# One of four PSUM copies moved from ScalarE to VectorE in a quantised attention, and the copies' element type changed

## The chip, the cores and the metric

The kernel runs on one core of a Trainium2 chip. The metric is the device time of one execution in microseconds; lower is better. A time is given as the median of several runs of the same program on the same chip.

## The reference, cut to what matters

The program is one layer of a perceiver: a quantised cross attention from 512 query rows to 8192 context rows, a causal self attention, and a gated feed-forward with 4-bit weights. Only the cross attention's core is touched. Per head (16 heads of 64) it is:

```python
q, k = _fq_sym(q, axis=-1), _fq_sym(k, axis=-1)       # rounded to 127 levels a row
v = _fq_sym(v, axis=2)                                 # 127 levels a column
attn = jnp.einsum('bhqd,bhkd->bhqk', q, k)             # 512 x 8192 scores a head
attn = jax.nn.softmax(attn.astype(jnp.float32), axis=-1)
attn = _fq_unsigned(attn, axis=-1)                     # rounded to 255 levels a row
out = jnp.einsum('bhqk,bhkd->bhqd', attn, v)
```

Since a row's maximum becomes 255, the rounded probabilities are the integers round(255 exp(s - max)), and the kernel holds them as 16-bit integers.

## The kernel before

`attend_quantised` works through 64 **slots**, one for each of 16 heads times 4 tiles of 128 queries. A slot covers 8192 keys in eight chunks of 1024. The engines run the slots as a software pipeline, in program order, and synchronise by counting semaphores. In slot n, TensorE and VectorE step through **positions** c = 0 to 7:

- TensorE, `scores` (L1388): two matmuls of 128x512 into one of two PSUM score buffers, two positions ahead of the step at which they are named; it waits until the copy of two chunks before has emptied the buffer.
- VectorE, `copy` (L1508): takes a chunk of 1024 scores from PSUM to SBUF (`at_sc`) and keeps its maximum. At c = 5 the eight maxima are those of the next slot: `find_max` (L1513) and `make_bias` (L1520) turn them into the bias of the exponential.
- ScalarE, `exps` (L1598): once the bias is there, two exponentials of 4096 elements each, in place, output as 16-bit integers.
- The first half of the probabilities is transposed by DMA (L1286, issued by SyncE into `at_probt_dma`), the second half by TensorE in **quarters** k = 0 to 3 of 1024 keys: `turns` (L1399) makes eight 128x128 transposes into one of two PSUM banks (`turn`, quarters 0 and 2 in bank 0, quarters 1 and 3 in bank 1). `turned_out` (L1605) on ScalarE copies a quarter from PSUM to SBUF (`at_probt`), read and written as 32-bit integers, 512 a row.
- TensorE, `sums` (L1408) multiplies a copied quarter with the values, `dma_sums` (L1420) the half that came by DMA.
- GpSimd scales and rounds the next head's values (L1346 to L1352) and moves finished heads out (L1358). VectorE's `output` (L1535) divides a finished head by its row sums.

What TensorE does beside the scores is written out by hand in `finish_slot`: in slot n it finishes the probabilities of slot n - 1 (called g). Before the change the places are: c = 0 `turns(g, 0)` and the sums of quarter 2 of g - 1, c = 1 `turns(g, 1)` and the sums of quarter 3 of g - 1, c = 2 first half of the DMA sums, c = 4 `turns(g, 2)`, c = 5 `turns(g, 3)`, c = 6 sums of quarters 0 and 1, c = 7 second half of the DMA sums. ScalarE's order in a slot is: first exponential, quarters 0 and 1 of the slot before, second exponential, quarters 2 and 3. The chunks are taken in the order 2, 3, 6, 7, 4, 0, 1, 5; the copy at c = 5 overwrites chunk 5, where the probabilities of quarters 2 and 3 lay, so it waits for `turns(g, 3)`.

Of the kernel before, what the change touches and what calls it, by code (L numbers as in the profile page):

```python
# [15 lines left out]
ACT = mybir.ActivationFunctionType  # L16
# [8 lines left out]
T = B * S // P  # L25
# [1183 lines left out]
def attend_quantised(chip, q_t, exp_scale, heads, v_scale, col, twice, o, ident32, ident16, x_d, x, stores, panels):  # L1209
# [24 lines left out]
    v_step, filled, copied = chip.sem("at_v_steps"), chip.sem("at_filled"), chip.sem("at_copied")  # L1234
    bias_ready, bias_step, exp_done = chip.sem("at_bias_ready"), chip.sem("at_bias_steps"), chip.sem("at_exp")
    dma_turned = [chip.sem(f"at_dma_turned{j}") for j in range(2)]
    turned, out_s = chip.sem("at_turned"), chip.sem("at_out_scalar")
    summed, dma_summed = chip.sem("at_summed"), chip.sem("at_dma_summed")
    dma_begun, magic_set = chip.sem("at_dma_begun"), chip.sem("at_magic_set")
    inv_step, o_taken, o_moved = chip.sem("at_inv_steps"), chip.sem("at_o_taken"), chip.sem("at_o_moved")  # L1240

    COPIED0, EXP0, TURNED0, DMA0, OUT0, SUMMED0, DSUM0, INV0, TAKEN0, MOVED0 = 2, 4, 8, 16, 2, 4, 2, 4, 2, 2
    with ExitStack() as ctx:
        magic = chip.sb(ctx, "at_magic", [P, 1], F32)
        v_room = twice[:].rearrange("p t h c d -> p (t h c d)").rearrange("p (j k d) -> p j k d", j=2, d=HD)
# [125 lines left out]
        @block.tensor  # L1373
        def _(pe):
            for j in range(2):
                pe.sem_inc(dma_turned[j], DMA0)
            pe.sem_inc(turned, TURNED0)
            pe.sem_inc(summed, SUMMED0)
            pe.sem_inc(dma_summed, DSUM0)

            def scores(h, n, pos):

                n, c = n % SLOTS, ORDER[pos]
                j, t = n // T, n % T
                pe.wait_ge(copied, COPIED0 + h * CH + pos - 1)
                for b in range(SC // HALF):
                    cols = slice(c * SC + b * HALF, c * SC + (b + 1) * HALF)
                    last = nc.tensor.matmul(score[pos % 2][:, b * HALF:(b + 1) * HALF], q_pair[j][:, t * P:(t + 1) * P],  # L1388
                                            kt[j][:, cols], start=True, stop=True)
                last.then_inc(filled, 1)  # L1390

            def turns(g, n, k):

                if k == 0:
                    pe.wait_ge(exp_done, EXP0 + 2 * g + 2)
                pe.wait_ge(out_s, OUT0 + 4 * g + k - 1)
                for b in range(GB):
                    at = k * SC + b * P
                    last = nc.tensor.transpose(turn[BANK[k]][:, b, :], prob[n % 2][1][:, at:at + P].bitcast(F16),  # L1399
                                               ident16[:])  # L1400
                last.then_inc(turned, 1)

            def sums(g, n, k):
                pe.wait_ge(out_s, OUT0 + 4 * g + k + 1)
                if k == 0 and n % T == 0:
                    pe.wait_ge(v_quantised, 2 * (g // T) + 2)
                for b in range(GB):
                    last = nc.tensor.matmul(outp[n // T][:, n % T, :], probt[k][:, b, :], v_int[n // T][:, EC // P + k * GB + b, :],  # L1408
                                            start=False, stop=(k == 3 and b == GB - 1))
                last.then_inc(summed, 1)  # L1410

            def dma_sums(i, g, n, half):
                if half == 0:
                    if n % T == 0:
                        head = 2 * i + n // T
                        pe.wait_ge(v_quantised, 2 * head + 1)
                        pe.wait_ge(o_taken, TAKEN0 + head + 1 - 2)
                    pe.wait_ge(dma_turned[n % 2], DMA0 + 16 * (i * (SLOTS // 2) + n // 2 + 1))
                for b in range(half * 2 * GB, (half + 1) * 2 * GB):
                    last = nc.tensor.matmul(outp[n // T][:, n % T, :], probt_dma[n % 2][:, b, :], v_int[n // T][:, b, :],  # L1420
                                            start=(b == 0), stop=False)
                if half == 1:
                    last.then_inc(dma_summed, 1)

            def inputs_ready(i, n):

                if n % T == 0:
                    k, j = n // SLOTS, (n % SLOTS) // T
                    pe.wait_ge(kt_loaded[j], (i + k) * 64 + (96, 64)[j])
                    pe.wait_ge(q_ready, 4 * (i + k) + 2 * j + 2)  # L1430

            def finish_slot(i, n, c):

                ii, m = (i, n - 1) if n else (i - 1, SLOTS - 1)
                g = i * SLOTS + n - 1
                if c == 0:
                    turns(g, m, 0)
                    if g:
                        sums(g - 1, (m - 1) % SLOTS, 2)
                elif c == 1:  # L1440
                    turns(g, m, 1)
                    if g:
                        sums(g - 1, (m - 1) % SLOTS, 3)
                elif c == 2:
                    dma_sums(ii, g, m, 0)
                elif c == 4:
                    turns(g, m, 2)
                elif c == 5:
                    turns(g, m, 3)
                elif c == 6:  # L1450
                    sums(g, m, 0)
                    sums(g, m, 1)
                elif c == 7:
                    dma_sums(ii, g, m, 1)

            def body(i, first, last):
                for n in range(SLOTS):
                    for c in range(CH):
                        ahead, pos = (n + 1, c + AHEAD) if c + AHEAD < CH else (n + 2, c + AHEAD - CH)
                        if not (last and ahead >= SLOTS):  # L1460
                            if pos == 0:
                                inputs_ready(i, ahead)
                            scores(i * SLOTS + ahead, ahead, pos)
                        if not (first and n == 0):
                            finish_slot(i, n, c)

            inputs_ready(0, 0)
            for c in range(CH + AHEAD):
                scores(c // CH, c // CH, c % CH)
                if c == 1:  # L1470
                    for k in range(KD):
                        last = nc.tensor.transpose(spread[1][:, k * P:(k + 1) * P], vmax[:, k * P:(k + 1) * P],
                                                   ident32[:])
                    last.then_inc(vs_turned, 1)
                if c == 3:
                    pe.wait_ge(vs_reduced, 1)
                    for q in range(2):
                        for k in range(KD):
                            last = nc.tensor.transpose(spread[q][:, k * P:(k + 1) * P],
                                                       col[:, q, k:k + 1].to_broadcast((P, P)), ident32[:])  # L1480
                        last.then_inc(vs_spread, 1)
            pe.wait_ge(scales_ready, 2)
            for i in range(PAIRS):
                body(i, i == 0, i == PAIRS - 1)
            for c in range(CH):
                finish_slot(PAIRS, 0, c)
            sums(HEADS * T - 1, SLOTS - 1, 2)
            sums(HEADS * T - 1, SLOTS - 1, 3)

        @block.vector  # L1490
        def _(dve):
# [24 lines left out]
            def make_bias(h, n):  # L1516
# [3 lines left out]
                nc.vector.tensor_scalar(bias[n % 2][:], neg_max[n % 2][:], qs_pair[j][:, t:t + 1], LN_TOP,  # L1520
                                        ALU.mult, ALU.add).then_inc(bias_ready, 1)

            def total_sum(head, j):
                dve.wait_ge(exp_done, EXP0 + 2 * T * (head + 1))
                nc.vector.tensor_reduce(total[j][:], part_sum[j][:], AX.X, ALU.add).then_inc(inv_step, 1)
# [12 lines left out]
            def body(i, first, last):  # L1538
                for n in range(SLOTS):
                    g = i * SLOTS + n  # L1540
                    for c in range(CH):
                        ahead, pos = (n + 1, c + AHEAD) if c + AHEAD < CH else (n + 2, c + AHEAD - CH)
                        if not (last and ahead >= SLOTS):
                            copy(i, ahead, pos)
                        done = None if n % T > 1 or first and n < 2 else 2 * i - 1 + n // T
                        j = (n // T + 1) % 2
                        if done is not None and n % T == 0 and c == 5:
                            total_sum(done, j)
                        if done is not None and n % T == 0 and c == 6:
                            inverse(done, j)  # L1550
                        if done is not None and n % T == 1 and c == 4:
                            output(done, j)
                        if c == 5 and not (last and ahead >= SLOTS):
                            find_max(i * SLOTS + ahead, ahead)
# [19 lines left out]
            for stored, count in stores:  # L1574
                dve.wait_ge(stored, count)
            each_pair(dve, body)
            total_sum(HEADS - 1, 1)
            inverse(HEADS - 1, 1)
            output(HEADS - 1, 1)
# [3 lines left out]
        def _(act):  # L1583
# [18 lines left out]
            def turned_out(g, k):  # L1602
                act.wait_ge(turned, TURNED0 + 4 * g + k + 1)
                act.wait_ge(summed, SUMMED0 + 4 * (g - 1) + k + 1)
                nc.scalar.activation(probt[k][:].bitcast(I32), turn[BANK[k]][:].bitcast(I32), ACT.Copy).then_inc(out_s, 1)  # L1605

            def body(i, first, last):
                for n in range(SLOTS):
                    g = i * SLOTS + n
                    exps(i, g, n, 0)  # L1610
                    if not (first and n == 0):
                        for k in range(2):
                            turned_out(g - 1, k)
                    exps(i, g, n, 1)
                    if not (first and n == 0):
                        for k in range(2, 4):
                            turned_out(g - 1, k)

            each_pair(act, body)
            for k in range(4):  # L1620
                turned_out(HEADS * T - 1, k)
            act.wait_ge(out_s, OUT0 + 4 * HEADS * T)
    chip.loads += 1


# [794 lines left out]
```

## Time and profile before

| what | value |
|---|---|
| median of 3 runs | 2667.59 us (2666.22 to 2669.35) |
| profiled execution, its own time | 2666.22 us |
| its span in the profile | 2664.4 us |
| TensorE matmul busy | 2483.9 us (93% of the span) |
| VectorE busy | 2035.2 us (76%) |
| ScalarE busy | 1093.7 us (41%) |
| GpSimd busy | 873.8 us (33%) |
| mean granted TensorE clock | 0.977 of full speed |

The stage in question is about a quarter of the span, from the first score copy at 1326.8 us to the last output of a head at 1983.5 us. Busy shares over the whole span mix stages with different limits, so the stage has to be read by itself. Busy time is the time in which at least one instruction of the engine runs; two neighbouring instructions of VectorE or ScalarE overlap a little in the records (the end of one and the start of the next), so the distance between starts is shorter than the duration.

### The profile page before, as it was taken

The page shows a single profiled execution, that of the slowest core. Times are in us where ns is not written, and L with a number is a line of the kernel's source. Part 1 is how long each engine was busy: PE and PEld are TensorE (multiplying, and loading weights), DVE is VectorE, ACT ScalarE, POOL GpSimd, SP SyncE. Part 2 cuts the span into 40 slices and gives each one's busy share as a digit, 9 for nine tenths or more (in the row PEclk, how much of TensorE's full clock was granted, in tenths as well). Part 3 has the DMA queues.
Part 4 walks back from the last instruction along what each step waited for, and adds up shares of the span by engine and source line. Part 5 has one row for each costly group of instructions (what it writes and reads, how often), then busy time and mean ns, then how long its engine had stood idle before and what let it go on. Part 6 is the DMA issues. An engine that isn't in the chain of part 4 may idle for free. (4 is left out here: it accounts for less than half of the span.)

```text
span 2664.4 us, 42948 instructions
## 1 busy us (share of the span) xinstructions
PE 2483.9 (93%) x16296; PEld 1281.4 (48%) x16296; DVE 2035.2 (76%) x2932; ACT 1093.7 (41%) x1171; POOL 873.8 (33%) x432
## 2 busy tenths in 40 slices
PE   6999999999999999999978888888869999999998
PEld 3444444444444444444445555555544458444444
DVE  7898878778777877877699999999966344666664
ACT  4222222222222222222289999999982125211101
POOL 0233222322322232232166566566541651011100
PEclk9999999999999999999999999999999985999999
DMA  6234443443453344344479989989982331000000
GB/s 261 58 88 122 126 105 92 126 117 88 110 134 104 85 126 117 97 109 126 113 198 218 223 200 214 222 201 212 222 230 83 118 79 35 1 16 16 1 4 32
DMA packets 557347, 321.57 MB, mean 121 GB/s; under 512 B 401968, under 2 KB 533296, under 8 KB 552368
## 3 DMA queue, kind: packets, MB, share of 16 engines
q1 hardware_dynamic: 557232, 319.91, 47.0%
q8 instruction: 87, 1.43, 0.2%
q14 instruction: 28, 0.23, 0.0%
HBM read 149.95 MB, written 69.21 MB: 82 GB/s over the span
## 5 line engine op out<-in xcount | busy, mean ns | idle before, releaser
L1508 DVE TENSOR_SCALAR_CACHE_REDUCE at_sc<-at_score 128x1024 f32<-128x1024 f32 x512 | 597.1, 1220 | 12.5 <-PE at_score L1388 7.9
L1598 ACT ACTIVATE at_sc<-at_sc,at_bias,at_qs 128x4096 uint16<-128x4096 f32 x128 | 486.5, 3800 | 19.1 <-DVE at_bias L1520 18.4
L881 PE MATMUL kv_vacc<-wt_stage,kv_xthi 128*128 128x512 f16 x1024 | 388.1, 379 | 1.3 <-PEq L282 1.3
L881 PE MATMUL kv_vacc<-kv_wlo,kv_xthi 128*128 128x512 f16 x1024 | 388.1, 379 | 0.0
L881 PE MATMUL kv_vacc<-wt_stage,kv_xtlo 128*128 128x512 f16 x1024 | 388.1, 379 | 0.0
L889 PE MATMUL kv_kacc<-kv_wk,q_t 128*128 128x512 f16 x1536 | 347.2, 379 | 0.0
L960 ACT ACTIVATE q_t<-q_t 128x512 f16<-128x512 f32 x128 | 77.3, 628 | 488.9 <-POOL q_t L1163 327.8
L1161 POOL TENSOR_TENSOR q_t<-kv_rows 128x512 f32<-128x512 f32 x32 | 40.9, 1279 | 690.8 <-DMA kv_rows<-in_ctx 610.2
L889 PEld LDWEIGHTS kv_kacc<-kv_wk,q_t 128*128 128x128 f16 x1536 | 150.3, 98 | 181.2
L966 ACT ACTIVATE o<-wt_stage 128x1024 f16<-128x1024 f32 x64 | 67.7, 1058 | 407.0 <-DVE wt_stage L1052 407.0
L889 PE MATMUL kv_kacc<-kv_wk,kv_xthi 128*128 128x512 f16 x768 | 228.4, 379 | 0.7 <-DVE kv_xtlo L738 0.7
L1063 DVE SCALAR_TENSOR_TENSOR wt_stage<-kv_vacc,kv_bias 128x512 f32<-128x512 f32 x128 | 87.8, 686 | 175.9 <-PE kv_vacc L881 168.8
L1388 PE MATMUL at_score<-x,at_q 128*128 128x512 f16 x512 | 157.4, 390 | 61.2 <-DVE at_sc L1508 49.0
L1033 DVE SCALAR_TENSOR_TENSOR wt_stage<-kv_kacc,wt_stage 128x512 f32<-128x512 f32 x224 | 150.9, 686 | 80.6 <-PE kv_kacc L889 77.4
L1388 PE MATMUL at_score<-wt_stage,at_q 128*128 128x512 f16 x512 | 154.8, 384 | 53.6 <-DVE at_sc L1508 45.9
L1346 POOL TENSOR_TENSOR wt_stage<-wt_stage,at_vi 128x2048 f32<-128x2048 f32 x32 | 145.5, 4546 | 126.3 <-DMA wt_stage<-values 126.3
L1399 PEld LDWEIGHTS at_turn<-ident,at_sc 128*128 128x128 f16 x2048 | 136.4, 98 | 62.5 <-ACT at_sc L1598 2.9
L1028 DVE SCALAR_TENSOR_TENSOR q_t<-q_t 128x512 f16<-128x512 f32 x128 | 158.7, 1279 | 7.0 <-ACT q_t L960 7.0
L1174 POOL TENSOR_TENSOR wt_stage<-wt_stage,kv_bias 128x1024 f32<-128x1024 f32 x32 | 87.3, 2730 | 230.0 <-DVE wt_stage L1033 230.0
L1399 PE MATMUL at_turn<-ident,at_sc 128*128 128x128 f16 x2048 | 157.1, 220 | 3.2 <-ACT at_probt L1605 3.2
L881 PEld LDWEIGHTS kv_vacc<-wt_stage,kv_xthi 128*128 128x128 f16 x1024 | 100.2, 98 | 122.2 <-issue 1.7
L881 PEld LDWEIGHTS kv_vacc<-wt_stage,kv_xtlo 128*128 128x128 f16 x1024 | 100.2, 98 | 120.8
(246 smaller groups left out, 4242.6 us busy)
## 6 DMA issues: line engine op xcount, KB each, us to landing
kv_rows<-in_ctx SPq DMA_DIRECT2D x64, 512.0 KB, 7.0
values<-wt_stage SPq DMA_DIRECT2D x32, 1024.0 KB, 6.4
keys_turned<-o SPq DMA_DIRECT2D x32, 1024.0 KB, 5.1
wt_stage<-values SPq DMA_DIRECT2D x16, 2048.0 KB, 8.8
wt_stage<-keys_turned SPq DMA_DIRECT2D x32, 512.0 KB, 5.1
x<-keys_turned SPq DMA_DIRECT2D x31, 512.0 KB, 5.1
x<-in_x SPq DMA_DIRECT2D x2, 2048.0 KB, 8.6
kv_wk<-in_wq SPq DMA_DIRECT2D x2, 2048.0 KB, 12.7
```

The costliest lines, as they stand in the source:

```text
L881: last = nc.tensor.matmul(v_acc[2 * s + c][:], a[s][:, k, :], b[:, c, k, :], start=(k == 0 and q == 0), stop=(k == KD - 1 and q == 2))
L889: last = nc.tensor.matmul(k_acc[bank][:], a[:, k, :], b[:, k, :], start=(k == 0 and q == 0), stop=(k == KH - 1 and q == 2))
L960: nc.scalar.activation(s_hi[:, n], s_rows[:, n], ACT.Copy, scale=X_SCALE).then_inc(s_hi_ready, 1)
L1028: nc.vector.scalar_tensor_tensor(out=s_lo[:, n], in0=s_rows[:, n], scalar=X_SCALE, in1=s_hi[:, n], op0=ALU.mult, op1=ALU.subtract).then_in ...
L1033: nc.vector.scalar_tensor_tensor(out=out, in0=k_acc[bank][:], scalar=UNSCALE, in1=other, op0=ALU.mult, op1=ALU.add).then_inc(k_taken, 1)
L1063: nc.vector.scalar_tensor_tensor(out=val[:, h:h + HALF // HD, s, :], in0=v_acc[2 * s + c][:].rearrange("p (h d) -> p h d", d=HD), scalar=U ...
L1174: nc.gpsimd.tensor_tensor(key[:, 0, :], key[:, 0, :], bias[:, 0:D], ALU.add)\
L1346: nc.gpsimd.tensor_tensor(v_raw[:, tiles], v_raw[:, tiles], vi_head[:].unsqueeze(1).to_broadcast((P, KVT // 2, HD)), ALU.mult).then_inc(v_ ...
L1388: last = nc.tensor.matmul(score[pos % 2][:, b * HALF:(b + 1) * HALF], q_pair[j][:, t * P:(t + 1) * P], kt[j][:, cols], start=True, stop=True)
L1399: last = nc.tensor.transpose(turn[BANK[k]][:, b, :], prob[n % 2][1][:, at:at + P].bitcast(F16), ident16[:])
L1508: nc.vector.tensor_scalar(sc[n % 2][:, c * SC:(c + 1) * SC], score[pos % 2][:], 1.0, None, ALU.mult, ALU.max, accum_out=part_max[n % 2][:, ...
L1598: nc.scalar.activation(prob[n % 2][e], sc[n % 2][:, e * EC:(e + 1) * EC], ACT.Exp, bias=bias[n % 2][:], scale=qs_pair[j][:, t:t + 1], accu ...
```

## The change

Quarter 3 is no longer copied from PSUM by ScalarE but by VectorE, in a new `turned_out` placed after the copy at c = 6, with its own semaphore `out_v`. ScalarE copies quarters 0, 1 and 2, all between the two exponentials. All these copies now read and write 16-bit unsigned integers, 1024 a row, in place of 32-bit ones, 512 a row; the bytes are the same. On TensorE the sums of quarter 2 move to c = 7 of the same slot and those of quarter 3 to c = 0 of the next. VectorE's `output` of a finished head moves from c = 4 to c = 2. The waits follow the new counts.

```diff
             def turns(g, n, k):
                 if k == 0:
                     pe.wait_ge(exp_done, EXP0 + 2 * g + 2)
-                pe.wait_ge(out_s, OUT0 + 4 * g + k - 1)
+                    pe.wait_ge(out_s, OUT0 + 3 * g)
+                elif k == 1 and g:
+                    pe.wait_ge(out_v, g)
+                elif k > 1:
+                    pe.wait_ge(out_s, OUT0 + 3 * g + k - 1)
...
             def sums(g, n, k):
-                pe.wait_ge(out_s, OUT0 + 4 * g + k + 1)
+                if k == 3:
+                    pe.wait_ge(out_v, g + 1)
+                else:
+                    pe.wait_ge(out_s, OUT0 + 3 * g + k + 1)
...
                 if c == 0:
                     turns(g, m, 0)
                     if g:
-                        sums(g - 1, (m - 1) % SLOTS, 2)
+                        sums(g - 1, (m - 1) % SLOTS, 3)
                 elif c == 1:
                     turns(g, m, 1)
-                    if g:
-                        sums(g - 1, (m - 1) % SLOTS, 3)
...
                 elif c == 7:
+                    sums(g, m, 2)
                     dma_sums(ii, g, m, 1)
...
             for c in range(CH):
                 finish_slot(PAIRS, 0, c)
-            sums(HEADS * T - 1, SLOTS - 1, 2)
             sums(HEADS * T - 1, SLOTS - 1, 3)
...
+            def turned_out(g):
+                dve.wait_ge(turned, TURNED0 + 4 * g + 4)
+                dve.wait_ge(summed, SUMMED0 + 4 * (g - 1) + 4)
+                nc.vector.tensor_copy(probt[3][:].bitcast(U16), turn[BANK[3]][:].bitcast(U16)).then_inc(out_v, 1)
...
+                        if c == 6 and not (first and n == 0):
+                            turned_out(i * SLOTS + n - 1)
...
-                        if done is not None and n % T == 1 and c == 4:
+                        if done is not None and n % T == 1 and c == 2:
                             output(done, j)
...
             each_pair(dve, body)
+            turned_out(HEADS * T - 1)
...
             def turned_out(g, k):
                 act.wait_ge(turned, TURNED0 + 4 * g + k + 1)
                 act.wait_ge(summed, SUMMED0 + 4 * (g - 1) + k + 1)
-                nc.scalar.activation(probt[k][:].bitcast(I32), turn[BANK[k]][:].bitcast(I32), ACT.Copy).then_inc(out_s, 1)
+                nc.scalar.activation(probt[k][:].bitcast(U16), turn[BANK[k]][:].bitcast(U16), ACT.Copy).then_inc(out_s, 1)
...
                     exps(i, g, n, 0)
                     if not (first and n == 0):
-                        for k in range(2):
+                        for k in range(3):
                             turned_out(g - 1, k)
                     exps(i, g, n, 1)
-                    if not (first and n == 0):
-                        for k in range(2, 4):
-                            turned_out(g - 1, k)
```

## Rows read from the trace of the kernel before

**Rows 1.** Header of the profile, and busy time of each engine over four slots.

```profile
span 2664.4 us, 42948 instructions
...
1600.99:1640.78 39.79, 32.90 (x450) 21.50 (x448) 39.17 (x76) 38.48 (x32) 25.23 (x13) 1.00 0.90 213
```

**Rows 2.** Waits from 1400 to 1900 us: in total, times, longest us.

```profile
PEld at_score L1388 <- DVE at_sc L1508: 141.1, 289, 1.0
...
ACT at_sc L1598 <- DVE at_bias L1520: 16.0, 49, 0.5
```

**Rows 3.** Timeline of VectorE: start us, duration us, instruction.

```profile
1600.78 0.21 DVE L1520 TENSOR_SCALAR at_bias<-at_nmax,at_qs 128x1 f32<-128x1 f32 x1
1601.00 1.23 DVE L1508 TENSOR_SCALAR_CACHE_REDUCE at_sc<-at_score 128x1024 f32<-128x1024 f32 x1
...
1607.87 1.22 DVE L1508 TENSOR_SCALAR_CACHE_REDUCE at_sc<-at_score 128x1024 f32<-128x1024 f32 x1
...
1609.21 1.23 DVE L1508 TENSOR_SCALAR_CACHE_REDUCE at_sc<-at_score 128x1024 f32<-128x1024 f32 x1
...
1638.78 0.42 DVE L1535 TENSOR_TENSOR at_o<-at_outp,at_inv 128x256 f32<-128x256 f32 x1
1639.12 1.22 DVE L1508 TENSOR_SCALAR_CACHE_REDUCE at_sc<-at_score 128x1024 f32<-128x1024 f32 x1
...
1640.57 0.22 DVE L1520 TENSOR_SCALAR at_bias<-at_nmax,at_qs 128x1 f32<-128x1 f32 x1
```

**Rows 4.** Timeline of ScalarE, one slot.

```profile
1601.03 3.80 ACT L1598 ACTIVATE at_sc<-at_sc,at_bias,at_qs 128x4096 uint16<-128x4096 f32 x1 [0.48 <-DVE at_bias L1520]
...
1604.83 1.06 ACT L1605 ACTIVATE at_probt<-at_turn 128x512 int32<-128x512 int32 x2
1605.78 3.80 ACT L1598 ACTIVATE at_sc<-at_sc,at_bias,at_qs 128x4096 uint16<-128x4096 f32 x1
```

**Rows 5.** Timeline of TensorE: transposes of quarters 0, 2 and 3, sums, scores.

```profile
1602.73 0.61 PE L1399 MATMUL at_turn<-ident,at_sc 128*128 128x128 f16 x8
1603.18 0.40 PE L1408 MATMUL at_outp<-q_twice,at_probt 128*128 128x64 f16 x8
1603.44 0.60 PE L1388 MATMUL at_score<-x,at_q 128*128 128x512 f16 x2
...
1607.31 0.61 PE L1399 MATMUL at_turn<-ident,at_sc 128*128 128x128 f16 x8
...
1608.45 0.61 PE L1399 MATMUL at_turn<-ident,at_sc 128*128 128x128 f16 x8
```

**Rows 6.** The bias instructions: ns min/median/max, first and last start us.

```profile
L1520 DVE TENSOR_SCALAR at_bias<-at_nmax,at_qs x64: 212/214/216, 1338.5 to 1967.6; 128x1 f32<-128x1 f32 x64
```

**Rows 7.** Groups of VectorE instructions, shapes apart: busy us, mean ns, idle before.

```profile
L1056 DVE TENSOR_TENSOR o<-wt_stage,o 128x1024 f16<-128x1024 f32 x64 | 126.7, 1980 | 0.0
L1047 DVE TENSOR_TENSOR wt_stage<-wt_stage,kv_inv 128x1024 f32<-128x1024 f32 x64 | 78.4, 1226 | 2.2
...
L1699 DVE COPY ca_kt<-ca_bk 128x512 f32<-128x512 f32 x8 | 5.5, 692 | 3.5 <-PE ca_bk L1685 3.5
...
L1907 DVE TENSOR_TENSOR space<-space,bias 128x1024 f16<-128x1024 f16 x2 | 1.4, 684 | 0.0
```

**Rows 8.** Timeline of ScalarE ahead of the stage: copies of 1024 out of PSUM.

```profile
1307.51 3.78 ACT L953 ACTIVATE q_t<-kv_kacc 128x1024 f16<-128x1024 f16 x4 [1.54 <-PE kv_kacc L871]
...
1332.18 1.02 ACT L1588 ACTIVATE v_scale<-at_turn 128x1024 f32<-128x1024 f32 x1 [9.40 <-PE at_turn L1479]
1333.10 1.02 ACT L1588 ACTIVATE v_scale<-at_outp 128x1024 f32<-128x1024 f32 x1
```

**Rows 9.** The DMA transposes of the probabilities.

```profile
DMA to landing us min/median/max: 6.6/7.2/9.4
```

**Rows 10.** Timeline of the stage's end, ScalarE.

```profile
1967.87 3.80 ACT L1598 ACTIVATE at_sc<-at_sc,at_bias,at_qs 128x4096 uint16<-128x4096 f32 x1
...
1976.42 1.08 ACT L1605 ACTIVATE at_probt<-at_turn 128x512 int32<-128x512 int32 x2
```

More of the change, by code:

```diff
@@ L1236, in attend_quantised @@
     dma_turned = [chip.sem(f"at_dma_turned{j}") for j in range(2)]
-    turned, out_s = chip.sem("at_turned"), chip.sem("at_out_scalar")
+    turned, out_v, out_s = chip.sem("at_turned"), chip.sem("at_out_vector"), chip.sem("at_out_scalar")
     summed, dma_summed = chip.sem("at_summed"), chip.sem("at_dma_summed")
@@ L1240, in attend_quantised @@
     inv_step, o_taken, o_moved = chip.sem("at_inv_steps"), chip.sem("at_o_taken"), chip.sem("at_o_moved")
-    COPIED0, EXP0, TURNED0, DMA0, OUT0, SUMMED0, DSUM0, INV0, TAKEN0, MOVED0 = 2, 4, 8, 16, 2, 4, 2, 4, 2, 2
+    COPIED0, EXP0, TURNED0, DMA0, OUT0, SUMMED0, DSUM0, INV0, TAKEN0, MOVED0 = 2, 4, 8, 16, 1, 4, 2, 4, 2, 2
     with ExitStack() as ctx:
@@ L1611, in body @@
                     if not (first and n == 0):
-                        for k in range(2):
+                        for k in range(3):
                             turned_out(g - 1, k)
                     exps(i, g, n, 1)
-                    if not (first and n == 0):
-                        for k in range(2, 4):
-                            turned_out(g - 1, k)
             each_pair(act, body)
-            for k in range(4):
+            for k in range(3):
                 turned_out(HEADS * T - 1, k)
-            act.wait_ge(out_s, OUT0 + 4 * HEADS * T)
+            act.wait_ge(out_s, OUT0 + 3 * HEADS * T)
     chip.loads += 1
```

## The prediction, made before the change was run

> **What bounds the kernel now.** I first read the header of the profile and one table of busy time by stretch, to find the stage that the edit touches and the engine that sets its pace [rows 1]. All edits lie in the quantised attention, which runs from about 1326 to 1984 us, and in four of its slots (39.79 us) VectorE is busy 39.17 us, ScalarE 38.48, TensorE 32.90 and GpSimd 25.23. So two engines are close to full, and VectorE leads with 0.62 us of rest in four slots, 0.155 a slot. The table of waits says the same from the other side: TensorE waits for VectorE's score copies, and ScalarE waits only for VectorE's bias, 16 us in 500 [rows 2].
>
> Then the timeline of each engine in steady state. A slot is the distance between two bias instructions: (1640.57 - 1600.78) / 4 = **9.95 us** [rows 3]. In it VectorE makes eight score copies. Inside the run of copies one follows the next after 1.145 us (1601.00 to 1607.87 is six of them) [rows 3]. One gap is regular: the copy at position 4 starts at 1607.87, its successor at 1609.21, 0.19 us more than the pitch; that copy overwrites the scores which the transposes of quarter 3 read, and those end at 1608.45 + 0.61 = 1609.06 on TensorE [rows 5]. Over the whole stage the bias instructions lie (1967.6 - 1338.5) / 63 = 9.99 us apart [rows 6], so the steady slot is all there is.
>
> ScalarE's slot is two exponentials of 3.80 us pitch and two pairs of copies out of PSUM, 1604.83 to 1605.78 = 0.95 us a pair: 7.60 + 1.90 = 9.50 us, and 0.45 us of waiting for the bias [rows 4].
>
> **The change part by part.** Per slot it (a) gives VectorE one more instruction, the copy of quarter 3 out of PSUM, 128x1024 of 16 bits, placed after position 6; (b) leaves ScalarE three such copies instead of four, but each over 1024 16-bit elements and not 512 32-bit ones, all three between the two exponentials; (c) moves TensorE's sums of quarter 2 from the next slot's position 0 to position 7, and those of quarter 3 from position 1 to 0; (d) moves the output of a finished head from position 4 to 2. It removes nothing from VectorE.
>
> (a) *VectorE.* The trace has no 16-bit read of PSUM on VectorE. Bounds for the pitch X: an instruction's cost behind another is length times rate plus a fixed part. 256 elements take 1639.12 - 1638.78 = 0.34 us of pitch and 1024 take 1.145 [rows 3], so 512 cycles are about 0.34 + 0.805 / 3 = 0.61 us. If the copy goes one element at a time it costs the upper bound, 1.145 us. If pairs of 16-bit elements go together it costs 0.61. No row supports less than a pair from PSUM; 0.34 us, four at a time, is the lower end, and even that is above the 0.155 us of rest. Which of them? The nearest rows by type are 16-bit in, 16-bit out, 1024 elements in 684 ns, where the same kind of instruction takes 1226 ns on 32 bits: pairs. The nearest by place is the PSUM copy of 512 32-bit elements, 692 ns, which shows no penalty for PSUM beyond one element a cycle [rows 7]. I take pairs, X = 0.61.
>
> The Trainium skill bears on this twice, in VectorE: DVE Perf Modes. "Why PSUM operands drop a tier" caps a PSUM operand at two 16-bit elements a cycle, which would give my 0.61 us; its "Rules for kernel authors" tells one to accept one element a cycle for work on a matmul's output, which would give 1.145. No row of this trace decides between the two sentences for 16 bits in PSUM.
>
> A slot therefore grows by X less whatever of the 0.155 us of rest it could use. The rest is the gap before position 5, caused by transposes that come two VectorE steps after position 3; the new instruction sits ahead of them, shifts them and the copy alike, and so leaves the gap. The slot becomes 9.95 + 0.61 = **10.56 us**. How often: the copy runs in slots 1 to 61 ahead of the last bias, 61 times. 61 x 0.61 = **37.2 us**. The copy in the last slots lies beside ScalarE's work.
>
> (b) *ScalarE.* Two copies of 1024 elements out of PSUM start 0.92 us apart (1332.18, 1333.10), and four 16-bit ones of the same size take 3.78 us together, 0.92 each beyond the first: 16 bits buy nothing there [rows 8]. New slot: 7.60 + 3 x 0.92 = **10.36 us**. That is more than the old 9.95 and less than the new 10.56, so ScalarE's own 0.86 us of extra work costs nothing as long as VectorE is at 10.56; were the VectorE copy free, it would cost 0.41 us a slot by itself. ScalarE is not relieved.
>
> The order on ScalarE matters too. Set zero at a bias. The transposes of quarter 2 end on TensorE at 1607.92 [rows 5], the copy of quarter 2 can start about 0.15 us later (the lag between the end of quarter 3's transposes and the copy they hold), at 7.1 + X. It used to run behind both exponentials; now the second exponential stands behind it, and ends at 7.1 + X + 0.92 + 3.80 = 11.8 + X, that is 1.85 us after the next bias. So ScalarE trails the bias by 1.85 us, where it waited for it before. Who waits for that? TensorE's transposes of quarter 0, queued at 1.73 us after a bias [rows 5], that is at 12.3 us, find their input at about 12.55: 0.25 us late. Behind them stand the sums and the scores of position 1, which VectorE wants only at 3.4 + X = 4.0 us after the bias; 2.0 + 0.45 (transposes) + 0.26 (sums) + 0.60 (scores) [rows 5] = 3.3, so it is covered by 0.7 us. The DMA transposes start 1.85 us later, and land in 7.2 us at the median, 9.4 at most [rows 9]; they started at 3.9 and are used at 4.0 + X + 10.56 = 15.2 after the bias: 3.9 + 1.85 + 9.4 = 15.15, just covered at the worst.
>
> *Tail.* After the last bias no score copies are left, and ScalarE sets the pace. Before, the last exponential ended at about 1976.43 and two copies followed before the transposes: 9.6 us after the exponential's predecessor was released at 1967.87 [rows 10]. Now it is 1.85 + 10.36 = 12.2 us, 2.6 more; the DMA transposes, which are nearly last there, come 1.85 later. I take 2.5 us.
>
> (c) and (d) cost nothing: TensorE has 39.79 - 32.90 us of rest in four slots, position 7 then holds scores, one quarter's sums and the DMA half's, 0.45 + 0.26 + 2 x 0.26 = 1.23 us [rows 5], in a step that is one score copy and the bias long, 1.145 + 0.53 [rows 3], and position 1 is emptied. The sums of quarter 3 at position 0 wait for the new copy, X after the copy of position 6, when scores and transposes (0.9 us) have used that time. Without this cover a slot would pay at most the 0.26 us of those sums. The output is the same 0.34 us in another place, and its last sums are a slot earlier's.
>
> **Sum.** 37.2 + 2.5 = 39.7 us on a profiled execution whose own time is 2666.2: 2705.9. The median of the runs shown is 1.4 us above it: **2707 us**, +1.5%.
>
> **Rivals.**
> - *One element a cycle on VectorE.* 61 x 1.145 = 69.8, with the tail 72.3: **2740 us**. For it: the PSUM copies in the trace are all at this rate. Against: their elements are all 32 bits.
> - *The loop through ScalarE binds.* Quarter 2's transposes (0.61 + 0.15), its copy (0.92), the exponential (3.80 + 0.15), quarter 0's transposes and back to quarter 2's: 1607.31 - 1602.73 = 4.58 us [rows 5], plus X, because the new copy lies in that stretch: 10.8 to 10.95 us if the 0.7 us of cover above are not there. At 10.92: 61 x 0.97 + 2.5 = 61.7, **2729 us**.
> - *The shared port.* Where VectorE's operand takes a port that GpSimd uses, it waits: one 16-bit output of two SBUF operands averages 1980 ns against 1226 [rows 7]. GpSimd is busy 63% of a slot [rows 1]. Such a wait of 0.75 us more, 61 times, gives 46 us on top: **2753 us**. The new copy has one operand in SBUF, its output. The Trainium skill, SBUF — State Buffer, "Who interferes with whom", lets a VectorE instruction with at most one SBUF input and outside the two-port modes go free of GpSimd; by that rule this rival is out.
> - *ScalarE alone binds.* If VectorE's copy costs under 0.41 us, the slot is 10.36: 61 x 0.41 + 2.5 = 27.5, **2695 us**.
> - *The other side: not slower.* The moved sums empty TensorE's position 1, so later transposes come sooner and the 0.19 us before position 5 goes. It would give back 0.19 x 62 = 12 us, **2656 us**, if the new work were hidden. It decides only if X is under 0.19 and ScalarE's copies are under 0.78 us each; 0.34 and 0.92 are the rows' nearest.
>
> **How the numbers follow.** Forecast (pairs, VectorE binds) 0.63; one element a cycle 0.17; the loop 0.11; the shared port 0.02; ScalarE alone 0.04; not slower 0.03. The range runs from ScalarE alone, less a microsecond, to one element a cycle and two more: 2694 to 2742; it leaves out the port and the other side. The forecast's own range is 2702 to 2713. 0.2% of this kernel, 5 us, is about what a measurement can tell from no change. Faster 0.02, same 0.02 (the last rival, and a partial hiding of it), slower 0.96.
>
> **What would show it.** In the changed profile: the new copy at 0.69 us duration (pairs) or 1.22; the bias 10.56 us apart; ScalarE's copies at 1.02 us each, three in a row, and no idle before the first exponential, which starts 1.8 us after its bias; VectorE's idle still under 0.2 us a slot. If TensorE's scores stop waiting for VectorE's copies, or VectorE waits for scores, the loop binds. The prediction is wrong if VectorE's slot holds new gaps, or if the copy's duration spreads.

## The result, and the profile after

The changed kernel takes **2708.37 us** at the median of 4 runs (2706.36 to 2709.26), against 2667.65 us for the kernel before in the same comparison. The ratio is 1.0152, with a 95% interval of 1.0141 to 1.0165: slower by 40.7 us. The forecast was 2707.

The profiled execution of the changed kernel took 2709.0 us, 42.8 more than that of before, and the spans differ by the same 42.8. First the header, busy time in 400 us of steady state, and busy time in the four slots from 1702.21 to 1744.60 us, in the order TensorE matmul, its weight loads, VectorE, ScalarE, GpSimd, then the granted clock, the DMA share and GB/s.

```profile
span 2707.2 us, 42900 instructions
...
1500.00:1900.00 400.00, 325.49 (x4234) 199.85 (x4231) 393.15 (x746) 393.11 (x265) 246.43 (x104) 1.00 0.84 197
...
1702.21:1744.60 42.39, 34.48 (x449) 21.19 (x448) 41.65 (x79) 41.63 (x29) 25.21 (x11) 1.00 0.85 204
```

Four slots are now 42.39 us long instead of 39.79 [rows 1]. VectorE is busy in 41.65 of them, so it rests 0.74 us, against 0.62 before. ScalarE has gone from 38.48 to 41.63, so by busy time it is level with VectorE; by the distances between its starts its work is 10.30 us a slot (e4 below), 0.29 less than the slot. TensorE's clock is granted in full in both.

The waits from 1400 to 1900 us (us in total, times, longest):

```profile
PEld at_score L1388 <- DVE at_sc L1513: 154.9, 366, 1.0
...
PEld at_turn L1403 <- ACT at_sc L1612: 24.1, 47, 0.7
ACT at_probt L1619 <- PE at_turn L1403: 6.6, 23, 0.4
```

TensorE's scores still wait for VectorE's copies, as in [rows 2]; VectorE remains the one that is waited for. ScalarE's wait for the bias, 16 us in [rows 2], is gone from this list. Two new ones stand there: quarter 0's transposes wait about 0.5 us a slot for the second exponential, and ScalarE waits a little for quarter 2's transposes.

VectorE's timeline, one slot's start and, from 1733.49 us on, another slot from bias to bias that holds a head's output (L1545):

```profile
1617.22 0.21 DVE L1525 TENSOR_SCALAR at_bias<-at_nmax,at_qs 128x1 f32<-128x1 f32 x1
1617.44 1.23 DVE L1513 TENSOR_SCALAR_CACHE_REDUCE at_sc<-at_score 128x1024 f32<-128x1024 f32 x1
...
1618.59 0.69 DVE L1531 COPY at_probt<-at_turn 128x1024 uint16<-128x1024 uint16 x1
1619.19 1.22 DVE L1513 TENSOR_SCALAR_CACHE_REDUCE at_sc<-at_score 128x1024 f32<-128x1024 f32 x1
...
1733.49 0.21 DVE L1525 TENSOR_SCALAR at_bias<-at_nmax,at_qs 128x1 f32<-128x1 f32 x1
...
1740.10 0.42 DVE L1545 TENSOR_TENSOR at_o<-at_outp,at_inv 128x256 f32<-128x256 f32 x1
1740.43 1.22 DVE L1513 TENSOR_SCALAR_CACHE_REDUCE at_sc<-at_score 128x1024 f32<-128x1024 f32 x1
...
1741.57 1.22 DVE L1513 TENSOR_SCALAR_CACHE_REDUCE at_sc<-at_score 128x1024 f32<-128x1024 f32 x1
...
1742.91 1.22 DVE L1513 TENSOR_SCALAR_CACHE_REDUCE at_sc<-at_score 128x1024 f32<-128x1024 f32 x1
...
1744.38 0.21 DVE L1525 TENSOR_SCALAR at_bias<-at_nmax,at_qs 128x1 f32<-128x1 f32 x1
```

The new copy has a duration of 0.69 us and a pitch of 1619.19 - 1618.59 = 0.60 us, where 1024 32-bit elements take 1.145, and nothing around it has become shorter. The last two copies, 1.34 us apart, show the old gap ahead of position 5 ([rows 3]), here in a slot that also pays for an output. That comes back below.

ScalarE, one slot (x2 is two instructions in one row):

```profile
1608.39 3.79 ACT L1612 ACTIVATE at_sc<-at_sc,at_bias,at_qs 128x4096 uint16<-128x4096 f32 x1
...
1612.17 1.92 ACT L1619 ACTIVATE at_probt<-at_turn 128x1024 uint16<-128x1024 uint16 x2
1614.24 1.02 ACT L1619 ACTIVATE at_probt<-at_turn 128x1024 uint16<-128x1024 uint16 x1 [0.16 <-PE at_turn L1403]
1615.16 3.79 ACT L1612 ACTIVATE at_sc<-at_sc,at_bias,at_qs 128x4096 uint16<-128x4096 f32 x1
...
1618.95 3.79 ACT L1612 ACTIVATE at_sc<-at_sc,at_bias,at_qs 128x4096 uint16<-128x4096 f32 x1
```

Against [rows 4] the three copies lie between the exponentials, the first exponential of a slot no longer waits for the bias (bias done at 1617.43, exponential at 1618.95, 1.5 us behind), and the small idle time is ahead of quarter 2's copy.

The instructions that mark the slots, over the whole stage (ns min/median/max, first and last start):

```profile
L1525 DVE TENSOR_SCALAR at_bias<-at_nmax,at_qs x64: 212/214/217, 1338.9 to 2007.8; 128x1 f32<-128x1 f32 x64
```

With [rows 6]: the 63 distances grew from 629.1 to 668.9 us, by **39.8 us**. From 1500 to 1900 us the slot is 9.95 us before and 10.59 after, by the first and last bias in that stretch. The stage ends with the last head's output:

```profile
2026.30 0.42 DVE L1545 TENSOR_TENSOR at_o<-at_outp,at_inv 128x256 f32<-128x256 f32 x1 [0.86 <-PE at_outp L1415]
```

From the last bias to its start it is 2026.30 - 2007.8 = 18.5 us, and 1983.5 - 1967.6 = 15.9 before: a tail **2.6 us** longer. 39.8 + 2.6, and 0.4 us by which the stage began later (1338.9 against 1338.5), are the 42.8.

### The profile page after: what moved, and what is told of

It reads as the page before. It is cut to its first block and busy times, and to the rows that moved or that the text cites. A ratio compares the mean times of both kernels' runs of the same rounds, so it can differ in the third digit from the quotient of the medians.

```text
span 2707.2 us, 42900 instructions
## 1 busy us (share of the span) xinstructions
PE 2515.2 (93%) x16296; PEld 1278.7 (47%) x16296; DVE 2074.8 (77%) x2996; ACT 1142.6 (42%) x1107; POOL 874.2 (32%) x432
## 5 line engine op out<-in xcount | busy, mean ns | idle before, releaser
L1619 ACT ACTIVATE at_probt<-at_turn 128x1024 uint16<-128x1024 uint16 x192 | 187.7, 1015 | 17.5 <-PE at_turn L1403 15.5
```

The costliest lines, as they stand in the source:

```text
L1619: nc.scalar.activation(probt[k][:].bitcast(U16), turn[BANK[k]][:].bitcast(U16), ACT.Copy).then_inc(out_s, 1)
```

## The experiments

Nine kernels were run. Ratios are to the kernel before, timed beside each group; "slot" is the distance of the bias instructions between 1500 and 1900 us. The last three runs look for the way forward.

| run | median us | ratio (95%) | slot us |
|---|---|---|---|
| changed kernel | 2708.37 | 1.0152 (1.0141 to 1.0165) | 10.59 |
| e1, type alone | 2746.57 | 1.0295 (1.0278 to 1.0313) | 11.21 |
| e2, move alone | 2706.46 | 1.0146 (1.0129 to 1.0163) | 10.60 |
| e3, even, then odd elements | 2743.79 | 1.0288 (1.027 to 1.0305) | 11.19 |
| e4, an eighth of the copy | 2693.40 | 1.0098 (1.0081 to 1.0114) | 10.31 |
| e5, output back at position 4 | 2704.75 | 1.0138 (1.0123 to 1.0154) | 10.54 |
| e6, before, transposes at 3 and 4 | 2660.91 | 0.9976 (0.9966 to 0.9985) | 9.80 |
| e7, changed, transposes at 3 and 4 | 2696.52 | 1.0109 (1.0093 to 1.0124) | 10.39 |
| e8, e6 and a later bias | 2655.63 | 0.9957 (0.9943 to 0.9971) | 9.85 in a profiled execution of 2663.6 us |
| e9, both at 4 and a later bias | 2657.14 | 0.9963 (0.9949 to 0.9976) | 9.72 |

### e1 and e2: the type and the move, each alone

```diff
# e1: the kernel before
-                nc.scalar.activation(probt[k][:].bitcast(I32), turn[BANK[k]][:].bitcast(I32), ACT.Copy).then_inc(out_s, 1)
+                nc.scalar.activation(probt[k][:].bitcast(U16), turn[BANK[k]][:].bitcast(U16), ACT.Copy).then_inc(out_s, 1)
```

> The kernel before with only the type changed: ScalarE's four copies of a slot over 1024 16-bit elements instead of 512 32-bit ones. Main theory (a slot is as long as the engine with most work in it): ScalarE's slot is 7.60 + 4 x 0.92 = 11.28 us against VectorE's 9.95, so ScalarE becomes the bound, its wait for the bias vanishes, and the time is 2667.6 + 62 x 1.33 + 2 = about 2752 us. Rival (the type change is covered, and all of the changed kernel's loss comes from the move): about 2668 us.

```diff
# e2: the changed kernel
-                nc.vector.tensor_copy(probt[3][:].bitcast(U16), turn[BANK[3]][:].bitcast(U16)).then_inc(out_v, 1)
+                nc.vector.tensor_copy(probt[3][:].bitcast(I32), turn[BANK[3]][:].bitcast(I32)).then_inc(out_v, 1)
...
-                nc.scalar.activation(probt[k][:].bitcast(U16), turn[BANK[k]][:].bitcast(U16), ACT.Copy).then_inc(out_s, 1)
+                nc.scalar.activation(probt[k][:].bitcast(I32), turn[BANK[k]][:].bitcast(I32), ACT.Copy).then_inc(out_s, 1)
```

> The changed kernel with every copy of a quarter in 32-bit words again, 512 a row, on both engines: the move alone. Main theory (VectorE alone sets the slot of the changed kernel): VectorE's copy costs 0.60 us of pitch as in 16-bit pairs, the slot stays 10.59 us, ScalarE falls to 7.58 + 3 x 0.475 = 9.0 us and gets about 1 us a slot of waiting; 2706 us, within 3 us of the changed kernel. Rival (ScalarE's longer copies or the loop through them carry part of the 0.64 us a slot): 2695 us or less.

Type alone cost 79 us, close to the 84 of the main theory. Busy time of e1 from 1500 to 1900 us (columns as above), and ScalarE's timeline in it:

```profile
1500.00:1900.00 400.00, 284.87 (x3979) 177.95 (x3978) 353.00 (x670) 400.00 (x289) 226.82 (x99) 1.00 0.81 187
```

```profile
1698.63 4.59 ACT L1598 ACTIVATE at_sc<-at_sc,at_bias,at_qs 128x4096 uint16<-128x4096 f32 x1
...
1702.42 2.72 ACT L1605 ACTIVATE at_probt<-at_turn 128x1024 uint16<-128x1024 uint16 x2
1704.23 4.60 ACT L1598 ACTIVATE at_sc<-at_sc,at_bias,at_qs 128x4096 uint16<-128x4096 f32 x1
```

ScalarE is busy 400.00 of 400 us and VectorE has fallen to 353: the bound has changed engines. Read the starts here, not the durations: an exponential is 4.59 us long in this row and 3.80 in [rows 4], but its successor starts 3.79 us after it, and the two copies take 1.81 us, 0.905 each. Half a slot is 3.79 + 1.81 = 5.60 us. In e1 the recorded durations of the exponential grew steadily, from 3.80 us at 1340 us to 4.77 at 1771, while the distances to the next start stayed at 3.79.

Move alone cost 39 us, as much as the changed kernel within the intervals. VectorE's copy, ScalarE's wait and the busy times of e2, from 1500 to 1900 us:

```profile
L1531 DVE COPY at_probt<-at_turn 128x512 int32<-128x512 int32 x38 | 26.1, 686 | 0.0
```

```profile
ACT at_probt L1619 <- PE at_turn L1403: 55.6, 38, 1.7
```

```profile
1500.00:1900.00 400.00, 320.56 (x4224) 202.29 (x4220) 393.20 (x744) 344.37 (x267) 246.77 (x105) 1.00 0.84 197
```

The copy takes 686 ns in 32-bit words, as in 16-bit ones. ScalarE is relieved of 393.11 - 344.37 = 49 us in 400, and the slot stays at 10.60: ScalarE's work is wholly covered by VectorE in the changed kernel. The wait says the same: ScalarE now rests 55.6 / 38 = 1.5 us a slot until quarter 2's transposes are there. This run also speaks against the loop among the prediction's rivals. Quarter 2's copy is a part of that loop and has become 0.45 us shorter; if the loop set the slot, the slot would have become shorter too. The two effects do not add: 79 and 39 us alone, 41 together, since each makes another engine the longest.

The Trainium skill, VectorE: DVE Perf Modes, "The TRN2 errata", says that viewing bf16 data as 32-bit integers halves the element count and VectorE's time. Here VectorE's copy out of PSUM took 686 ns both ways, so for this copy the measurement differs. ScalarE's copy out of PSUM, of which that sentence does not speak, did gain: two in 0.95 us [rows 4] against 1.81.

### e3: even elements first, then odd

```diff
-                nc.vector.tensor_copy(probt[3][:].bitcast(U16), turn[BANK[3]][:].bitcast(U16)).then_inc(out_v, 1)
+                nc.vector.tensor_copy(probt[3][:].bitcast(U16).rearrange("p b (m e) -> p b e m", e=2),
+                                      turn[BANK[3]][:].bitcast(U16).rearrange("p b (m e) -> p b e m", e=2)).then_inc(out_v, 1)
```

> The changed kernel with VectorE's 16-bit copy walking even elements first and then odd ones, so neighbours in the stream are two elements apart; same bytes moved. Main theory (16-bit neighbours go in pairs, and VectorE sets the slot): the copy takes 1.22 us instead of 0.69, the slot 11.13 us, the time 2708.4 + 61 x 0.53 = 2741 us. Rival (the 0.69 us does not come from pairs): the copy stays at 0.69 us and the time at 2708. Second rival (VectorE is not what sets the slot): the copy takes 1.22 us but the time grows by less than half of 33 us.

VectorE's timeline of e3, the copy and the instruction behind it:

```profile
1709.63 1.31 DVE L1531 COPY at_probt<-at_turn 128x1024 uint16<-128x1024 uint16 x1
1710.84 0.16 DVE L1540 RECIPROCAL at_inv<-at_total 128x4 f32<-128x4 f32 x1
```

The same bytes in another order, in the source and in the destination alike, take 1.21 us of pitch instead of 0.60: neighbouring 16-bit elements go in pairs, and without neighbours they don't. That is close to the upper bound of the prediction, 0.07 us above the 1.145 us of 1024 32-bit elements in a row. The Trainium skill, VectorE: DVE Perf Modes, "Why PSUM operands drop a tier", caps an operand in PSUM at two 16-bit elements a cycle; 686 ns for 1024 of them, as for 512 32-bit words in e2, agrees. The time grew by 2743.8 - 2708.4 = 35.4 us; 61 x 0.61 = 37. Nearly all of what was added on VectorE reached the end, so VectorE sets the slot.

### e4: most of VectorE's copy left out

```diff
-                nc.vector.tensor_copy(probt[3][:].bitcast(U16), turn[BANK[3]][:].bitcast(U16)).then_inc(out_v, 1)
+                tiles = slice(0, GB if g < 1 else 1)
+                nc.vector.tensor_copy(probt[3][:, tiles].bitcast(U16), turn[BANK[3]][:, tiles].bitcast(U16)).then_inc(out_v, 1)
```

> The changed kernel with VectorE copying only the first of quarter 3's eight 128-element blocks after the first slot (seven eighths of that copy left out; the sums then use old data for them). VectorE's copy falls to about 0.14 us. Main theory (each slot is the longest of VectorE's 10.13 us and ScalarE's 10.36 to 10.4): ScalarE binds, 2667.6 + 62 x 0.43 + 2.6 = 2697 us, VectorE shows about 0.25 us a slot of idle. Rival (ScalarE's work is covered whatever it is): VectorE's 10.13 to 10.18 us a slot, 2680 us. Rival (the loop quarter 2's transposes, its copy, the exponential, quarter 0's transposes binds): 10.5 us a slot or more, 2703 us.

Busy times and two waits of e4 from 1500 to 1900 us:

```profile
1500.00:1900.00 400.00, 322.86 (x4352) 196.01 (x4353) 386.31 (x769) 400.00 (x273) 249.71 (x110) 1.00 0.87 203
```

```profile
PEld at_turn L1403 <- ACT at_probt L1620: 42.2, 78, 0.8
...
DVE at_sc L1513 <- PE at_turn L1403: 9.7, 29, 0.4
```

ScalarE is busy 400.00 of 400, VectorE rests 13.7 us, or 0.35 a slot, and the slot is 10.31 us. So ScalarE's sum is the floor of this arrangement, 2 x 3.79 + 3 x 0.905 = 10.30 us, slightly under the 10.36 of the prediction. The loop through quarter 2's copy and the second exponential does not hold the slot here, since ScalarE, which is a part of it, never stands still. As a test of that rival's price the run is weak: the loop contains VectorE's copy, so by the prediction's own sum it too would be near 10.3 us here. What refutes the price of 10.8 us and more is the changed kernel's slot of 10.59 us, and e2.

### e5: the output back at position 4

```diff
-                        if done is not None and n % T == 1 and c == 2:
+                        if done is not None and n % T == 1 and c == 4:
                             output(done, j)
```

> The changed kernel with VectorE's output of a finished head back at position 4. Theory from the two traces: at position 4 the output fills the time in which VectorE otherwise waits for quarter 3's transposes ahead of the copy of position 5 (distance 1.26 us after it instead of 1.34 and a separate 0.33), so moving it to position 2 cost about 0.2 us in one slot of four; putting it back saves 15 x 0.2 = 3 us, 2705.4 us, and the slots with an output become 0.2 us shorter. Rival (the place of the output costs nothing, as the prediction said): no difference, 2708.4.

VectorE's timeline of e5 in the same slot as the one shown above for the changed kernel:

```profile
1731.38 0.21 DVE L1525 TENSOR_SCALAR at_bias<-at_nmax,at_qs 128x1 f32<-128x1 f32 x1
...
1740.28 0.42 DVE L1545 TENSOR_TENSOR at_o<-at_outp,at_inv 128x256 f32<-128x256 f32 x1
1740.62 1.22 DVE L1513 TENSOR_SCALAR_CACHE_REDUCE at_sc<-at_score 128x1024 f32<-128x1024 f32 x1
...
1742.07 0.21 DVE L1525 TENSOR_SCALAR at_bias<-at_nmax,at_qs 128x1 f32<-128x1 f32 x1
```

The output is directly ahead of the copy of position 5, and that copy starts 0.34 us after it, without a gap: the 0.20 us in which VectorE would wait for quarter 3's transposes are filled. The slot from bias to bias is 1742.07 - 1731.38 = 10.69 us in e5 and 1744.38 - 1733.49 = 10.89 in the changed kernel. Over the stage the traces show 0.20 us in 12 slots and 0.10 in the 3 near its ends, 2.7 us; the medians differ by 3.6. The intervals of the two ratios overlap, so the median alone would not carry this; the profile's slots do.

### e6 and e7: quarters 2 and 3 transposed one position earlier

```diff
# e6: the kernel before; e7: the changed kernel
-                elif c == 4:
+                elif c == 3:
                     turns(g, m, 2)
-                elif c == 5:
+                elif c == 4:
                     turns(g, m, 3)
```

> The kernel before with TensorE's transposes of quarters 2 and 3 one position earlier, at 3 and 4 instead of 4 and 5. Theory: the 0.2 us in which VectorE waits ahead of the copy of position 5 goes, in the three slots of four that have it; VectorE's slot falls from 9.95 to 9.80 us, still above ScalarE's 9.50: 2667.6 - 47 x 0.2 = 2658 us. Rival (transposes at position 3 have to wait for ScalarE's copy of quarter 0 and hold the scores behind them): no gain or a loss, 2668 us or more.

> The changed kernel with TensorE's transposes of quarters 2 and 3 one position earlier. If VectorE's sum alone sets the slot: 0.2 us less in each slot, 10.39 us, but ScalarE's 10.36 to 10.4 is now level with it: 2708.4 - 61 x 0.19 = 2697 us. Rival (the loop through quarter 2's copy or ScalarE's late copy of quarter 0 holds the earlier transposes): less than half of the 12 us is gained, 2703 us or more.

VectorE's score copies (busy us, mean ns, idle before) of the kernel before, from 1400 to 1900 us, then of e6 and of e7, from 1500 to 1900 us:

```profile
L1508 DVE TENSOR_SCALAR_CACHE_REDUCE at_sc<-at_score 128x1024 f32<-128x1024 f32 x403 | 469.9, 1220 | 4.4
```

```profile
L1508 DVE TENSOR_SCALAR_CACHE_REDUCE at_sc<-at_score 128x1024 f32<-128x1024 f32 x328 | 379.9, 1220 | 0.3
```

```profile
L1513 DVE TENSOR_SCALAR_CACHE_REDUCE at_sc<-at_score 128x1024 f32<-128x1024 f32 x309 | 359.9, 1219 | 0.3
```

The idle time ahead of the copies is gone. e6 gained 7.1 us against 9.6 expected, its interval is clear of 1; its slot fell by 0.15 us as expected. From the first bias to the last its trace is 9.4 us shorter (619.7 against 629.1), but the tail behind the last bias is 1.9 us longer (17.8 against 15.9) and the stage begins 1.2 later. e7 gained 11.9 us, the 12 expected, down to a slot of 10.39, just above ScalarE's 10.30.

### e8 and e9: a later bias too

```diff
# e8: e6, and in VectorE's body (e9: the same, with both transposes at c == 4)
-                        if c == 5 and not (last and ahead >= SLOTS):
-                            find_max(i * SLOTS + ahead, ahead)
-                            make_bias(i * SLOTS + ahead, ahead)
+                        if c == 6 and not (last and n + 1 >= SLOTS):
+                            find_max(i * SLOTS + n + 1, n + 1)
+                            make_bias(i * SLOTS + n + 1, n + 1)
```

> The kernel of the run before last (the kernel before, transposes of quarters 2 and 3 one position earlier), and on VectorE the maximum and the bias one position later, behind the copy of position 6, so that the wait of about 0.12 us for the last chunk's maximum is covered. Theory: VectorE's slot falls by another 0.1 us to 9.7, ScalarE's 9.50 still fits: 2652 us. Rival (ScalarE, started 1.15 us later, delivers quarter 0's copy too late for the transposes at position 3, and TensorE's scores behind them come late): 2660 us or more.

> The kernel before with the transposes of quarters 2 and 3 both at position 4, and on VectorE the maximum and the bias behind the copy of position 6. Theory: quarter 3's transposes still end ahead of the copy of position 5, so the 0.2 us wait goes as in the run with positions 3 and 4, the 0.12 us wait for the last chunk's maximum is covered, and the transposes no longer come before ScalarE's copy of quarter 0 is done: VectorE's slot about 9.7 us, 2652 us, and no waits of the transposes for ScalarE. Rival (ScalarE, started 1.15 us later after each bias, or the DMA transposes issued behind it, hold TensorE anyway): 2656 us or more, as with positions 3 and 4.

Both beat the kernel before: e8 by 12.4 us (2655.63), e9 by 10.6. They cannot be told from each other, and their intervals overlap with that of e6, so what the later bias adds to e6, 4 to 5 us by the medians, is not clear of the noise. e8 lies between its two theories. Its profiled execution is its slowest, 2663.6 us, so its trace is no picture of its median; it shows, from 1500 to 1900 us,

```profile
PEld at_turn L1399 <- ACT at_probt L1605: 29.8, 34, 1.0
PEld at_outp L1420 <- DMA at_probt_dma<-at_sc: 15.8, 11, 2.6
```

and e9, whose trace is near its median,

```profile
PEld at_outp L1420 <- DMA at_probt_dma<-at_sc: 12.7, 10, 2.1
PEld at_score L1388 <- issue: 9.1, 10, 0.9
PE at_outp L1420 <- DMA at_probt_dma<-at_sc: 8.5, 7, 1.6
...
DVE at_sc L1507 <- PE at_score L1388: 4.8, 7, 1.1
```

In e9 the transposes no longer wait for ScalarE, and still the time is no better. What is left are waits of up to 2 us for the DMA transposes, where e6 had 0.6 us of them in all over the same 400 us. The bias now lies one score copy later, and with it the exponentials and the DMA transposes behind them. TensorE's scores are then late in turn, and VectorE waits 4.8 us for them, 0.12 a slot; in the trace these waits lie only in every fourth slot, of up to 10.67 us, and the other slots are 9.47 to 9.81 us long. The rival of e9's expectation stands in its DMA half: the slot is at 9.72 us, near ScalarE's 9.50, and the DMA transposes are what comes next. Whether an earlier issue of the DMA transposes would free the rest was not tried.

## Why the prediction was right, and which step missed

- **VectorE sets the slot: shown.** e3 adds 0.61 us to its work and the time follows, e2 takes 49 us in 400 from ScalarE and the time stays within 2 us.
- **The copy at 0.61 us, pairs of 16-bit elements: shown.** Pitch 0.60, and 1.21 without neighbours (e3). The 61 copies are 36.6 us. That it would be pairs was a judgement between the nearest rows by type and by place, not something that a row of before showed.
- **ScalarE is not relieved, and costs nothing: shown.** It went from 38.5 to 41.6 us in four slots, and taking its extra work away again changes nothing (e2). Its floor is 10.30 us (e4) against 10.36 predicted.
- **The lag behind the bias, and its cover: right in kind.** ScalarE trails by 1.5 to 1.9 us (1.85 predicted). Quarter 0's transposes come 0.5 us late, where 0.25 was predicted, inside the 0.7 us of cover. The DMA transposes were awaited only 0.6 us in the whole stage.
- **The tail, 2.5 us: 2.6 measured.**
- **"(c) and (d) cost nothing": wrong for (d).** The prediction counted the output as the same 0.34 us in another place. In the kernel before it stood directly ahead of the copy that waits for quarter 3's transposes and filled the 0.19 us gap in one slot of four; at position 2 it fills nothing. The error was to charge an instruction its own duration and not to look at what gap it stood in. It cost 2.7 us in the 15 slots with an output (e5). With it, 36.6 + 2.7 is 39.3 of the 39.8 us by which the slots grew, and the slot is 10.59 us instead of 10.56. The forecast had this term at nothing.
- **The rivals.** One element a cycle: its price was right (e3 is at 2743.8, the rival said 2740), its condition false. ScalarE alone: 2695 predicted for it, 2693.4 measured once VectorE's copy is cut (e4). The loop: its price was 10.8 us or more and the slot is 10.59; e2 shortens the loop and the slot stays. The shared port: the copy's durations are 681 to 692 ns over 64 instances, with GpSimd busy 60% of the time, so nothing held it. The other side: its 12 us are real (e7), but the change does not bring them; that takes earlier transposes.

That the forecast of 2707 lies only 1.4 us under the median is in part luck. The sum was made for a profiled execution, 2705.9 us, and the changed kernel's took 2709.0, 3.1 us more: the 2.7 us of the output and some tenths at the start and in the tail, less 0.6 us because a copy is 0.60 us and not 0.61. The rest of the gap is hidden by how the profiled executions happen to lie to their medians, 1.4 us under before and 0.6 us above after.

The range of 2694 to 2742 was wider than these steps needed. Its upper end came from the one question that no row of before decided: whether 16-bit elements out of PSUM go in pairs.

## What to carry to other kernels

When two engines are nearly level, as VectorE and ScalarE were here with 9.95 and 9.50 us a slot, add up each one's slot after the change and take the larger: work moved onto the fuller engine cost its full pitch times the count, whatever it relieved elsewhere. A change of element type can weigh more than the move it comes with (79 us against 39, each alone), and its worth differs by engine, so price each engine's copy by a row of its own. Before an instruction is moved, look at whether it now fills a wait; and look for such a wait itself, as a gain of 7 us (e6) came from letting the thing that is waited for start one step earlier.

## What the runs showed of the hardware

- VectorE copied 128x1024 16-bit integers out of PSUM in 686 ns where neighbours follow each other, in 1310 where even elements go first and then odd ones, and the same bytes as 512 32-bit words in 686.
- ScalarE took 0.905 to 0.92 us of pitch for 1024 16-bit elements and 0.475 for the same bytes as 512 32-bit ones.
- In e1, where ScalarE's instructions followed each other without a gap, the recorded durations grew from one to the next (an exponential from 3.80 to 4.77 us); the distances between starts stayed at 3.79. In e4, also busy in 400.00 of 400 us, they stayed near 3.80.
